# Attention's values and their weights as high and low parts in a fused MoE, attention, MoE kernel

## The edit

- The attention weights (relu squared) are written as a high part (ScalarE, a second Square of the same tile) and a low part (VectorE, a new stage `part`, one slot behind the score). v is split by VectorE. The value matmul is three F32R matmuls in place of one in fp32.
- The normalisation's scale and bias and the biases of the projections are folded into the projection weights once, at the start (a matmul with a 128x128 matrix made from the scale and bias, and an addition). The normalised row keeps 127 of its 128 numbers and a one in the last place. The bias matmul of v, and the scale and bias on ScalarE, are gone; ScalarE copies the transposed rows as the high part, and VectorE takes the low part straight from PSUM.
- q and k, whole and high part, are made by ScalarE (two activations of 128x512 each); VectorE does only the low parts.
- The gate's Silu is one instruction of 128x1024 in place of two of 128x512.
- The slots of attention and of the second routing stand in another order, and attention begins three slots later after the first experts. The constants come in two transfers.

```diff
-    dict(stats0=0, stats1=1, rstd=2, root=3, norm0=4, norm1=5, turn0=6, split0=7, turn1=8, split1=9, logits=10,
-         third_a=11, shift=11, silu=12, third=12, first_a=13, softmax=13, times_a=14, order=14, rank=15, act_a=15,
-         select=16, rest=16, third_b=17, times_b=17, prefix=17, act_b=18, place=18, down=19, residual=20, weights=20),
+    dict(stats0=0, stats1=1, rstd=2, root=3, norm0=5, norm1=6, turn0=7, split0=8, turn1=9, split1=10, logits=11, shift=12,
+         silu=13, softmax=14, order=15, third_a=16, rank=17, select=17, third=17, first_a=18, prefix=18, times_a=19,
+         place=20, act_a=20, rest=20, weights=21, third_b=21, times_b=22, act_b=23, down=25, residual=26),
...
-ATT = dict(stats=-21, rstd=-18, norm0=-13, norm1=-12, turn0=-11, scale0=-10, split0=-9, turn1=-9, scale1=-8, split1=-7,
-           qk=-6, silu_qk=-5, make_q0=-4, v0=-4, make_k0=-3, silu_v0=-3, make_k1=-1, v1=-1, silu_v1=0, make_q1=1,
-           gate0=3, silu_g0=4, gate1=4, silu_g1=5, times_g0=8, add_bias=-6, project0=9, residual0=10,
-           times_g1=16, project1=17, residual1=18)
+ATT = dict(stats=-22, rstd=-18, root=-17, norm0=-14, norm1=-13, turn0=-12, split0=-11, turn1=-10, split1=-9, qk=-7,
+           silu_qk=-6, make_q0=-5, make_k0=-5, v0=-5, low_q0=-4, low_k0=-4, silu_v0=-4, split_v0=-4, make_k1=-3, gate0=-3,
+           low_k1=-2, silu_g0=-2, make_q1=-1, v1=-1, low_q1=0, silu_v1=0, split_v1=0, gate1=1, silu_g1=2, add_bias=6,
+           times_g0=8, project0=9, residual0=10, times_g1=16, project1=17, residual1=18)
-ATT_PERIOD, STAGGER, PREP_START = 16, 8, 21
+ATT_PERIOD, STAGGER, PREP_START = 16, 8, 19
...
-    base = EXP_START + len(TILES[0]) + 8
+    base = EXP_START + len(TILES[0]) + 11
...
+            at(base + b * ATT_PERIOD + SCORE[m] + 1, "part", b, m)
...
-LATE = ("times_b",)
+LATE = ("times_b", "split_v0", "split_v1") + LOWS
...
+    if stage[0] == "part":
+        return 2.5
...
# TensorE
+                if name == "fold_s":
+                    pe.wait_ge(lnf_done, 1)
+                    pe.wait_ge(ws_loaded, 16)
+                    u = use["fold"] = take_rp()
+                    mm(half(u.t, 0), lnf[:], wsf[:, 0:HALF], start=True, stop=True)
+                    mm(u.t[:, HALF:O_OUT], lnf[:], wsf[:, HALF:O_OUT], start=True, stop=True).then_inc(u.full, 1)
...
-                    pe.wait_ge(a_done, 8 * b + m + 1)
+                    pe.wait_ge(al_done, 8 * b + m + 1)
...
-                    last = mm(acc[k].t, vf[:, cut], half(ua[m % 2], s), start=(j == 0), stop=(j == KT - 1))
+                    last = product(acc[k].t, v_h[:, cut], v_l[:, cut], half(a_h[m % 2], s), half(a_l[m % 2], s),
+                                   start=(j == 0), stop=(j == KT - 1))
...
-                        mm(o, tile(ax_h, s), ws_l[:, 0:HID], start=False, stop=False)
-                        last = mm(o, ones[:], bv[:], start=False, stop=True)
+                        last = mm(o, tile(ax_h, s), ws_l[:, 0:HID], start=False, stop=True)
...
# ScalarE
-                if name in ("scale0", "scale1"):
+                if name in ("split0", "split1"):
...
-                    act_fn(half(axf, h), u.t, ACT.Identity, bias=c(C_LNB), scale=c(C_LNS)).then_inc(u.free, 1)
+                    act_fn(half(ax_h, h), u.t, ACT.Copy).then_inc(axh_done, 1)
...
+                elif name in MAKE:
...
+                    act_fn(whole, half(qkf, h), ACT.Identity, bias=c(bb), scale=c(w))
+                    act_fn(high, half(qkf, h), ACT.Identity, bias=c(bb), scale=c(w)).then_inc(kqh_done, 1)
...
-                    for kk in range(2):
-                        last = act_fn(half(gate[h], kk), half(u.t, kk), ACT.Silu, bias=c(C_BG + kk))
-                    last.then_inc(u.free, 1)
+                    act_fn(gate[h][:], u.t[:], ACT.Silu).then_inc(u.free, 1)
...
                 act_fn(ua[m % 2][:], u.t[:], ACT.Relu, scale=1.0 / N).then_inc(u.free, 1)
                 act.wait_ge(u.free, u.freed)
+                act_fn(a_h[m % 2][:], ua[m % 2][:], ACT.Square)
                 act_fn(ua[m % 2][:], ua[m % 2][:], ACT.Square).then_inc(a_done, 1)
...
# VectorE
-                    normed(b, ("att", b), xna, D, h).then_inc(xna_done, 1)
+                    v.tensor_copy(half(xna, h).rearrange("p (t d) -> p t d", d=D)[:, :, D - 1], const[:, K_ONES:K_ONES + 4])
+                    normed(b, ("att", b), xna, D - 1, h).then_inc(xna_done, 1)
...
-                    v.tensor_copy(half(ax_h, h), half(axf, h)).then_inc(axh_done, 1)
-                    dve.wait_ge(axh_done, 2 * b + h + 1)
-                    low(half(ax_l, h), half(axf, h), half(ax_h, h)).then_inc(axl_done, 1)
...
+                    dve.wait_ge(axh_done, 2 * b + h + 1)
+                    low(half(ax_l, h), u.t, half(ax_h, h)).then_inc(u.free, 1)
+                elif name in ("split_v0", "split_v1"):
...
+                    v.tensor_copy(v_h[:, cut], vf[:, cut]).then_inc(vh_done, 1)
+                    dve.wait_ge(vh_done, 2 * b + q + 1)
+                    low(v_l[:, cut], vf[:, cut], v_h[:, cut]).then_inc(vl_done, 1)
...
-                    v.tensor_scalar(whole, half(qkf, h), c(w), c(bb), ALU.mult, ALU.add).then_inc(kqf_done, 1)
-                    dve.wait_ge(kqf_done, 4 * b + n + 1)
-                    v.tensor_copy(high, whole).then_inc(kqh_done, 1)
...
                     low(rest, whole, high).then_inc(kql_done, 1)
...
+            def part(b, m):
+                dve.wait_ge(a_done, 8 * b + m + 1)
+                low(a_l[m % 2][:], ua[m % 2][:], a_h[m % 2][:]).then_inc(al_done, 1)
...
```

More of the change, by code:

```diff
@@ L30 @@
 BROWS = H - P
-WS = 2 * HID + D + 2 * D
-O_QK, O_OUT = 2 * HID, 2 * HID + D
-C_LNS, C_LNB, C_BQK, C_BG, C_QW, C_KW, C_QB, C_KB, C_HB, C_GB = 0, 1, 2, 3, 5, 6, 7, 8, 9, 10
+WS = 2 * (2 * HID + D) + 2 * D
+O_QK, O_OUT, O_BIAS = 2 * HID, 2 * HID + D, 2 * HID + 3 * D
+C_LNS, C_LNB, C_QW, C_KW, C_QB, C_KB, C_HB, C_GB = range(8)
 C_BOR = C_GB + E
@@ L41 @@
 NTMAX = 48
-K_ID, K_MARGIN, K_TRI, K_ONES, K_E, K_J = 0, P, P + E * E, 2 * P + E * E, 3 * P + E * E, 3 * P + E * E + E
+K_ID, K_MARGIN, K_ONES, K_E, K_J = 0, P, P + E * E, P + E * E + E, P + E * E + 2 * E
 K_STEP = K_J + NTMAX
 NCONST = K_STEP + KT * E
+K_TRI, K_ALL, K_FOLD, NEARLY = 0, P, 2 * P, 3 * P
 class Group:
@@ L83 @@
          weights=19),
[L84 to L86 removed]
+    dict(stats0=0, stats1=1, rstd=2, root=3, norm0=5, norm1=6, turn0=7, split0=8, turn1=9, split1=10, logits=11, shift=12,
+         silu=13, softmax=14, order=15, third_a=16, rank=17, select=17, third=17, first_a=18, prefix=18, times_a=19,
+         place=20, act_a=20, rest=20, weights=21, third_b=21, times_b=22, act_b=23, down=25, residual=26),
 ]
 TABLE = [1, 6]
[L90 to L93 removed]
+ATT = dict(stats=-22, rstd=-18, root=-17, norm0=-14, norm1=-13, turn0=-12, split0=-11, turn1=-10, split1=-9, qk=-7,
+           silu_qk=-6, make_q0=-5, make_k0=-5, v0=-5, low_q0=-4, low_k0=-4, silu_v0=-4, split_v0=-4, make_k1=-3, gate0=-3,
+           low_k1=-2, silu_g0=-2, make_q1=-1, v1=-1, low_q1=0, silu_v1=0, split_v1=0, gate1=1, silu_g1=2, add_bias=6,
+           times_g0=8, project0=9, residual0=10, times_g1=16, project1=17, residual1=18)
 SCORE, VALUE = [2 * m - 2 for m in range(KT)], [2 * m for m in range(KT)]
[L95 to L96 removed]
+ATT_PERIOD, STAGGER, PREP_START = 16, 8, 19
+MAKE, LOWS = [tuple(f"{k}_{part}" for part in ("q0", "k0", "k1", "q1")) for k in ("make", "low")]
+PARTS_QK = (1, 0, 3), (0, 0, 5), (0, 1, 7), (1, 1, 7)
 EXP_START = 50
[L98 removed]
+WEIGHTS = dict(last_a=0, high_a=1, low_a=3, last_e=6, high_e=8, high_down=10, low_e=12, norm_s=15, fold_s=16, bias_s=17, high_s=18, low_s=22)
 def group_of(i):
@@ L105, in schedule @@
 def schedule():
-    rank = ["exp", "score", "value", "att", "weights", "prep", "table", "value_first", "comb"]
+    rank = ["exp", "score", "part", "value", "att", "weights", "prep", "table", "value_first", "comb"]
     slots = []
@@ L163, with run @@
 SLOTS = schedule()
-def run(weights, prep, table, exp, comb, att, score=None, value=None, order=None):
+def run(weights, prep, table, exp, comb, att, score=None, value=None, part=None, order=None):
     for slot in SLOTS:
@@ L182, in run @@
                 score(*a)
+            elif stage == "part" and part:
+                part(*a)
             elif stage in ("value", "value_first") and value:
@@ L197, in vector_order @@
         return 1
-    return 3 if name in LATE or stage[0] == "prep" and name in ("split0", "split1") else 4 if stage[0] == "comb" else 2
+    if stage[0] == "part":
+        return 2.5
+    return 3 if name in LATE or name in ("split0", "split1") else 4 if stage[0] == "comb" else 2
 def scalar_order(stage):
@@ L275, in build @@
         ws_h, ws_l = sb("ws_h", [P, O_OUT], F32R), sb("ws_l", [P, O_OUT], F32R)
[L276 to L277 removed]
+        wo = sb("wo", [P, O_BIAS - O_OUT])
         col = sb("col", [P, NCOL])
@@ L331, in build @@
         ua = [sb(f"ua{k}", [P, N]) for k in range(2)]
+        top[0] = here
+        a_l = [sb(f"a_l{k}", [P, N], F32R) for k in range(2)]
```

(105 more changed lines are left out.)

22 lines of the change are left out of this document (8 added, 14 removed).

## What the kernel has to compute

```python
xn = (x - mu) / jnp.sqrt(var + EPS) * ln_scale + ln_bias
hid = silu(xn @ W_hidden + b_hidden)                 # 128 -> 512
v, gate = hid[..., :256], hid[..., 256:]
qk = silu(xn @ W_qk + b_qk)                          # 128 -> 128
q, k = qk * os_weight[0] + os_bias[0], qk * os_weight[1] + os_bias[1]
attn = square(relu(einsum('bid,bjd->bij', q, k) / n))
out = einsum('bij,bjd->bid', attn, v) * gate
return out @ W_out + b_out
```

## Baseline

| | |
|---|---|
| time, median of 3 runs | 1215.35 us (1214.38 to 1219.91) |
| the profiled execution's own time / its span | 1217.71 us / 1215.7 us |
| TensorE matmul busy | 1017.2 us (84%), 5812 instructions |
| VectorE busy | 741.3 us (61%), 2321 |
| ScalarE busy | 550.4 us (45%), 1107 |
| GpSimd busy | 498.9 us (41%), 524 |
| share of the chain of waits that ended last | TensorE 75%, VectorE 9%, GpSimd 5%, ScalarE 2% |
| largest line of that chain | value matmul, line 613, 18% |

### Its profile

One profiled execution on the slowest core, in us unless ns is written; L12 is line 12 of the kernel. 1 busy time (PEld: TensorE's weight loads), 2 busy tenths in 40 slices (PEclk: granted clock), 3 DMA queues, 4 the chain that ended last, 5 costly groups with the idle time before them and its releaser, 6 DMA issues.

```text
span 1215.7 us, 20314 instructions
## 1 busy us (share of the span) xinstructions
PE 1017.2 (84%) x5812; PEld 831.7 (68%) x5812; DVE 741.3 (61%) x2321; ACT 550.4 (45%) x1107; POOL 498.9 (41%) x524
## 2 busy tenths in 40 slices
PE   2666589989998899999999999999979888999000
PEld 2566578979998666667676766766669788999000
DVE  5788778665676655767574748564465564576222
ACT  3222145557765454454545454444345545776000
POOL 1176544550675365504040505050504040577676
PEclk9778789999999999999999999999989999999555
DMA  9211223343553111101010101110113234465222
GB/s 373 75 50 46 91 73 96 105 148 114 152 156 102 49 44 40 35 3 34 1 36 1 35 1 35 53 36 1 35 40 108 70 111 126 147 185 158 91 79 72
DMA packets 74283, 97.44 MB, mean 80 GB/s; under 512 B 14273, under 2 KB 62274, under 8 KB 73794
## 3 DMA queue, kind: packets, MB, share of 16 engines
q1 hardware_dynamic: 57794, 62.56, 15.5%
q0 software_dynamic: 16384, 33.59, 9.6%
HBM read 46.81 MB, written 49.28 MB: 79 GB/s over the span
## 4 chain that ended last, share of the span: by engine, by line
PE 75%; DVE 9%; issue 6%; POOL 5%; DMA 2%; ACT 2%; SPq 1%; POOLq 0%; DVEq 0%; ACTq 0%
PE accs L613 18%; PE rp L455 6%; PE rp L456 5%; PE rp L457 5%; POOL yg L1263 5%; PE rp L563 4%; PE rp L564 4%; PE rp L565 4%; PE rp L508 3%; PE accs L580 3%; PE rp L509 3%; PE accs L581 3%; PE m L461 3%; PE rp L553 3%; PE m L656 2%
## 5 line engine op out<-in xcount | busy, mean ns | idle before, releaser
L1239 POOL DMA_INDIRECT xs<-xn,idx x256 | 251.7, 983 | 480.4 <-DVE idx L1016 406.8
L1263 POOL DMA_INDIRECT yg<-ys,row x256 | 243.9, 953 | 230.5 <-DMA ys<-yo 127.4
L613 PE MATMUL accs<-ua,vf 128*128 128x512 f32 x512 | 236.6, 594 | 0.0
L613 PEld LDWEIGHTS accs<-ua,vf 128*128 128x128 f32 x512 | 95.7, 190 | 82.6 <-issue 76.1
L1115 DVE TENSOR_TENSOR es_l<-rp,es_h 128x256 fp32r<-128x256 f32 x156 | 65.7, 421 | 115.8 <-ACT u L752 105.0
L817 ACT ACTIVATE ua<-rp 128x1024 f32<-128x1024 f32 x64 | 65.5, 1023 | 143.0 <-PE rp L457 134.4
L563 PE MATMUL rp<-wb,es_h 128*128 x312 | 116.8, 374 | 7.0 <-issue 6.1
L1144 DVE SCALAR_TENSOR_TENSOR X<-yg,w,X 128x128 f32<-128x128 f32 x256 | 78.4, 347 | 68.7 <-DMA yg<-ys,row 66.4
L745 ACT ACTIVATE es_h<-rp 128x256 fp32r<-128x256 f32 x156 | 59.7, 383 | 102.1 <-PE rp L565 96.2
L564 PE MATMUL rp<-wb,es_l 128*128 x312 | 103.1, 331 | 0.0
L565 PE MATMUL rp<-wb,es_h 128*128 x312 | 102.7, 329 | 0.0
(11 more groups left out here) (192 smaller groups left out, 2406.5 us busy)
## 6 DMA issues: line engine op xcount, KB each, us to landing
xld<-xs SPq DMA_DIRECT2D x156, 128.0 KB
ys<-yo SPq DMA_DIRECT2D x156, 128.0 KB
X<-x SPq DMA_DIRECT2D x8, 512.0 KB, 15.9
xs<-xn,idx POOLq DMA_INDIRECT x256
xs<-zero SPq DMA_DIRECT2D x32, 128.0 KB
yg<-ys,row POOLq DMA_INDIRECT x256
out<-X SPq DMA_DIRECT2D x16, 256.0 KB
xs<-zero SPq DMA_DIRECT2D x4, 896.0 KB, 14.2
```

Of the source, the lines that this page charges most:

```text
L613: last = mm(acc[k].t, vf[:, cut], half(ua[m % 2], s), start=(j == 0), stop=(j == KT - 1))
L1239: gp.indirect_dma_start(out=xs[g.k], out_offset=at, in_=tile(xn[xn_no(i)], t), in_offset=None)\
L1263: gp.indirect_dma_start(out=yg[:, at % 4, q, j, :], out_offset=None, in_=ys[g.k], in_offset=place)\
```

## Expected

TensorE was taken to bound attention: 49 us of work saved, less 16 and 8 us of waiting, gave 25 us gained or somewhat more. The forecast was 1183 us, range 1165 to 1206.

## Measured

New time over old: 0.9836, so faster.

The changed kernel took 1196.47 us (median of 4 runs, 1195.27 to 1199.01) against 1215.03 us: 18.6 us less, ratio 0.9836 [0.9804, 0.9867]. The profiled execution has a span of 1197.0 us; its time, 1199.01 us, was the longest of the four.

The account below looks back on a forecast made before the run.

Parts of the forecast that it names:

- The sum under the forecast: Whole kernel: 49 us of TensorE work saved, less 16 and 8 us of waiting, 25 us gained or somewhat more.
- the 7.5 us estimated for it: Attention: the bias matmul of v goes, 64 of 256 columns, by half of 0.23 us, an estimated 7.5 us.
- TensorE was the bound in attention, and 49 us of its work go: Attention: TensorE busy all the time; its work shrinks by some 49 us, all on the path, to about 55.5 a batch.
- the 0.16 us of the forecast: Attention: three high/low products, 0.70 us, replace a 0.86 us fp32 value matmul; 0.16 us less for each of 256.
- VectorE gets 10 us more a batch: Attention: subtractions add 10.4 us and splitting v 4.3 a batch, some 4.8 are given back; up by 10 us.
- TensorE will now and then wait, 24 us in all: Attention: the score-to-value road grows to 4.5 us; waits of 2 us a batch and 8 us for the early batches.
- the forecast's other side: Attention: VectorE, in order and almost full, delays 64 value steps 1.1 us each, 70 against 49; 1236 us; slower 0.07.
- 55.5 plus 2: Quiet batch of attention: about 55.5 us of TensorE work, plus 2 us of waiting.
- the early batches: Attention batches where the first layer's gathered rows are still being added: VectorE about 55 of 55.5 us, 8 us of waiting.
- the sum's end: Last line of the sum: 49 - 16 - 8 = 25 us gained, with no term for the time behind attention.

## Afterwards

### Why the prediction held, and where it was off

The forecast was a gain, set at 1183 us, with 1165 to 1206 as range; 1196.5 us was measured. The way, the cause and the range held; the gain was 18.6 us where 32 had been named. The sum under the forecast gave only 25, and the point was set 7 us below it without a reason. That the time lies as near to the sum as it does is in part luck: the saving in work was put 5 us too high, the waiting 3.5 us too high, and 5.5 us behind attention were left out.

**The main cause.** The value matmuls are cheaper: a 128x128x512 matmul took 0.86 us in fp32 (two instructions of 0.43) and takes 3 x 0.23 = 0.70 us as three products of high and low parts. With fp32 value matmuls put back and all else new, the kernel took 1219.5 us, 23 us more than the changed one and 1.0029 times the kernel before [1.0007, 1.0051]; attention took 443.5 us, as before. So the rest of the change (slots, bias matmul, q and k on ScalarE, and the waits for the low parts) gives no gain when taken together: in that run TensorE worked 8.2 us less in attention than before the change, most of it the bias matmul if the 7.5 us estimated for it hold, and stood idle 8.0 us more. What its parts are worth one by one was not run. The Trainium skill, "FP8 and Floating Point Precision", section "TensorE Precision Notes", says that true fp32 takes 4 passes through the array; the trace comes near it, with 0.86 us against 0.23 for one F32R matmul, 3.7 times.

**TensorE was the bound in attention, and 49 us of its work go.** Held in kind, some 5 us too high. It was busy in 444.1 of 445.3 us before; after, it works 42.3 us less there and 44.3 us less in the whole run. Where it hardly waits the price was right: in one half-batch of the changed kernel it is busy 25.3 of 25.6 us (637.9 to 663.5), and 27.9 of 27.9 us in the same one with the fp32 value matmuls put back, 2.6 us for 16 matmuls, which is the 0.16 us of the forecast. Where the missing 5 us are was not shown; some 1.6 us lie behind one long wait, at a lower clock (last section).

**VectorE gets 10 us more a batch.** Roughly right: a quiet batch went from 37.66 to 45.09 us, 7.4 more. The subtractions took 1.22 us where 1.3 had been estimated (0.6 us a batch), splitting v 3.8 us where 4.3 had been; the rest of the difference, some 1.4 us, is more work given back than forecast. ScalarE's increase was not put into numbers and was the larger one: 28.96 to 40.84 us a batch, for the second square and for q and k.

**TensorE will now and then wait, 24 us in all.** The size was right: idle time in attention rose from 1.2 to 21.7 us, and the 70 us of the forecast's other side did not come. A quiet batch took 57.8 us where 55.5 plus 2 had been forecast. The second batch with much else on VectorE (the tables of the routing, 61.5 us) had not been foreseen, as only the early batches had been.

**Why it waits.** The forecast named two causes at once, VectorE in order and almost full, and the longer road from a score to its value step. The runs separate them:

| what was taken away | on the road | VectorE's work | attention | two half-batches | all the rest |
|---|---|---|---|---|---|
| nothing | | | 421.8 us | 66.6 | 355.2 |
| the split of v, 27 us on VectorE | no | less | 422.5 | 67.3 | 355.2 |
| the second square, 1.05 us a step on ScalarE | yes | as it was | 411.8 | 67.0 | 344.8 |
| the subtraction but for 8 columns, some 1.1 us a step on VectorE | yes | less | 404.8 | 60.4 | 344.4 |

The two half-batches are the one with TensorE's longest wait (518.0 to 548.7 us in the changed kernel) and the one with the tables of the routing (721.4 to 757.2). In all the rest the road costs: relu, two squares and the subtraction, 1.02 + 1.06 + 1.04 + 1.22 = 4.3 us where relu and one square were 2.1. About a microsecond a step taken off it gives 10.4 us in that part when it goes from ScalarE and 10.8 us when it goes from VectorE, so nearly the same on either engine, and 27 us taken from VectorE off the road give nothing.

In the half-batch with the longest wait it is VectorE, in order and almost full, as the forecast had it for the early batches. VectorE is busy there for 29.8 of 30.7 us, and the subtraction started 2.5 us after its square was done. With one square the half-batch took 30.7 us again and the wait was 3.9 us again; with the short subtraction it took 26.1 us and the wait was 0.9. These 4.6 us are most of the 7 by which the short subtraction gave more (17 us) than the missing square (10). Another 1.9 us come from the half-batch with the tables, where VectorE works 27.0 of 35.8 us; the cause there stays open.

The waits for the gate's multiplication are TensorE's largest, 12.5 us. Put one slot earlier, the multiplication made the kernel 7 us slower (1203.3 us), and the wait went over to the subtraction (17.5 us in 18 waits): 3.4 us were gained in the half-batch with the longest wait, and some 10 lost in the others. A name in a list of waits is the last link, not the cause.

**The step that failed** is the sum's end: nothing was put down for the time behind attention. That stretch went from 330.7 to 336.2 us. In the profiles of the five other variants with the new slots of the second routing it was 336.0 to 340.3 us. With the second routing back in its old slots it was 329.0 us, while attention grew from 421.8 to 427.9, and the kernel took 1195.2 us: the new slots trade one for the other and gain nothing. The new order of attention's own stages was not run by itself. The account of the two profiled executions is -2.5 ahead of the first projection (a stretch that varied by 8 us among the variants), -42.3 of work and +20.5 of waiting in attention, and +5.5 behind it.

### What to carry to other kernels

Where an engine is busy all the time, a cheaper instruction gains its price difference only until the next road shows: price the road that feeds it (here from a score to its value step) link by link against the work that the engine has in between, and expect to lose there part of what was gained. Before moving the stage that a list of waits names, take a piece of length from the road and a piece of load off it, in separate runs, and compare them stretch by stretch: here the length of the road moved the time nearly everywhere, and in one half-batch it was the work that stood ahead on a full engine. The sums over the whole stage hid that. And a list of slots that spreads work better in one stage may hand the bill to the stage behind it, so read the time of each stage.

### What the runs showed of the hardware

A single wait can cost more than its length. Around the 3.94 us for which TensorE stood idle in the changed kernel (540.4 to 544.3 us), the busy time by stretch shows the granted clock in the third column from the end:

```profile
536.00:540.30 4.30, 4.30 (x21) 3.27 (x18) 4.09 (x14) 3.97 (x5) 0.00 (x0) 1.00 0.00 0
544.40:548.70 4.30, 4.30 (x12) 3.41 (x13) 4.27 (x12) 0.00 (x0) 3.38 (x4) 0.60 0.12 48
550.00:556.00 6.00, 6.00 (x32) 5.03 (x32) 2.24 (x9) 3.86 (x5) 4.47 (x6) 1.00 0.14 56
```

Behind the wait the clock fell to 0.60 on the mean, most of the stretch at the lower of its two levels (1.2 of 2.4 GHz): the value matmuls start 0.43 us apart (545.18 and 545.61), where matmuls of the same size start 0.23 us apart ahead of the wait (539.75 and 539.98) and behind the stretch (548.03 and 548.26). Eight matmuls at 0.2 us more are about 1.6 us on top of the 3.9. With one square in place of two, a wait of the same length in the same place was followed by the same: the mean clock of the half-batch was 0.94 in both runs, and 1.00 with the short subtraction, where the wait was 0.9 us.

On ScalarE a scale and a bias read per partition cost time: over 128x512 the plain Copy from PSUM took 0.58 us, the Silu with one such bias 0.68 (before), the Identity with scale and bias from PSUM 0.78 (before), from SBUF 0.80. The function itself made no difference where neither is read per partition: over 128x1024 from PSUM the Relu and the Silu of v took 1.02 us each. The rows (busy us, mean ns, idle before), the second and third from the kernel before:

```profile
L808 ACT ACTIVATE ax_h<-m 128x512 fp32r<-128x512 f32 x12 | 6.9, 578 | 0.0
...
L805 ACT ACTIVATE gate<-rp,col 128x512 f32<-128x512 f32 x28 | 17.7, 684 | 29.9 <-PE rp L457 29.9
...
L785 ACT ACTIVATE ax_lf<-m,col 128x512 f32<-128x512 f32 x12 | 9.3, 778 | 12.6 <-PE m L461 12.6
...
L825 ACT ACTIVATE q_h<-xn,col 128x512 fp32r<-128x512 f32 x12 | 9.6, 802 | 0.0
```

The Trainium skill, "ScalarE: Activation LUTs", section "What ACT_TABLE_LOAD costs", gives about 93 ns for each such operand; the steps of 0.10 and 0.10 us agree. So making q and k twice with both operands, at 0.80 us each, was dearer than it looks beside the square of a tile twice as wide at 1.06.
